# A graph network's last two layers: ScalarE scales the tile sums, GpSimd adds them to the nodes, the output leaves in five pieces

**Trace summary.** How to read it: one execution, slowest core, us unless ns; L and a number is a source line. 1 busy time by engine, 2 the same in 40 slices (tenths; PEclk the granted TensorE clock), 3 DMA queues, 4 the chain that set the end, 5 groups by cost and what they waited for, 6 DMA issues and landing times.

```text
span 1193.9 us, 32135 instructions
## 1 busy us (share of the span) xinstructions
PE 952.2 (80%) x12003; PEld 716.9 (60%) x12003; DVE 950.6 (80%) x1297; ACT 577.2 (48%) x1404; POOL 658.2 (55%) x446
## 2 busy tenths in 40 slices
PE   4986767788999999999994877777777288856884
PEld 3665547775454444444442677776777288855883
DVE  8988989996766666665656479999999759987986
ACT  6441138885110111110111277777777359956994
POOL 1018888888787887788788888899800000000000
PEclk9989776656999999999997588889898569997998
DMA  7663216654757756575663177777773599956992
GB/s 157 136 153 80 56 31 214 204 202 117 216 172 217 217 169 219 173 224 170 213 168 116 21 272 276 269 270 268 274 293 115 221 415 348 358 202 224 346 345 72
DMA packets 87992, 245.21 MB, mean 205 GB/s; under 512 B 38267, under 2 KB 39067, under 8 KB 87909
## 3 DMA queue, kind: packets, MB, share of 16 engines
q1 hardware_dynamic: 71700, 228.86, 53.9%
q10 hardware_dynamic: 2465, 13.60, 5.0%
q0 software_dynamic: 13744, 1.59, 4.1%
HBM read 176.60 MB, written 66.92 MB: 204 GB/s over the span
## 4 chain that ended last, share of the span: by engine, by line
PE 42%; DVE 31%; issue 16%; ACT 8%; ACTq 1%; DVEq 1%; DMA 0%; SPq 0%
PE ps L1734 25%; ACT arena L693 5%; PE ps L1514 4%; DVE arena L1000 4%; PE ps L1686 3%; DVE arena L1009 3%; PE ps L1540 2%; DVE arena L1086 2%; DVE arena L1014 2%; DVE h_room L1014 2%; PE ps L1465 1%; PE ps L1590 1%; DVE arena L1208 1%; DVE base_room L1236 1%; DVE hl_room L1236 1%
## 5 line engine op out<-in xcount | busy, mean ns | idle before, releaser
L621 POOL DMA_INDIRECT w_table<-wpa,slot_i x425 | 652.8, 1536 | 209.0 <-issue 209.0
L1734 PE MATMUL ps<-arena,hl_room 125*128 125x500 f16 (+1 forms) x1750 | 344.7, 353 | 2.8 <-DVE hl_room L1272 2.0
L1734 PEld LDWEIGHTS ps<-arena,hl_room 125*128 125x128 f16 x1750 | 155.5, 97 | 163.9 <-issue 5.4
L761 ACT ACTIVATE part_room<-ps 128x500 f16<-128x500 f32 (+1 forms) x70 | 38.0, 543 | 311.6 <-PE ps L1734 311.6
L1493 PE MATMUL ps<-arena 125*128 125x128 f16 (+1 forms) x1300 | 141.7, 239 | 58.6 <-ACT arena L667 53.9
L1281 DVE SCALAR_TENSOR_TENSOR part_room<-ps,part_room 128x500 f16<-128x500 f32 (+1 forms) x70 | 43.5, 621 | 123.3 <-ACT part_room L761 123.3
L1497 PE MATMUL ps<-arena 125*128 (+1 forms) x1300 | 136.9, 206 | 0.0
L667 ACT ACTIVATE arena<-ps 128x384 f32<-128x384 f32 x325 | 130.7, 506 | 7.2 <-PE ps L1497 5.4
L1493 PEld LDWEIGHTS ps<-arena 125*128 125x128 bf16 x1300 | 91.9, 105 | 63.5 <-ACT arena L667 51.2
L1497 PEld LDWEIGHTS ps<-arena 125*128 125x128 bf16 x1300 | 115.3, 109 | 0.4
L1514 PE MATMUL ps<-arena 125*128 125x64 f16 x1976 | 72.7, 197 | 36.9 <-DVEq L1370 19.0
(11 more groups left out here) (280 smaller groups left out, 1622.1 us busy)
## 6 DMA issues: line engine op xcount, KB each, us to landing
arena<-oht_table SPq DMA_DIRECT2D x38, 832.0 KB, 6.6
h_room<-slot_rows SPq DMA_DIRECT2D x50, 416.0 KB, 3.9
oht_table<-h_room SPq DMA_DIRECT2D x50, 416.0 KB
hl_room<-slot_rows SPq DMA_DIRECT2D x25, 832.0 KB
arena<-slot_rows SPq DMA_DIRECT2D x25, 832.0 KB, 4.7
arena<-ohs_table SPq DMA_DIRECT2D x25, 832.0 KB, 6.2
hl_room<-in_edge_attr_dram ACTq DMA_DIRECT2D x17, 750.0 KB
ohs_table<-xs_room SPq DMA_DIRECT2D x25, 448.0 KB
```

The lines of the kernel that those rows point to most:

```text
L621: pool.indirect_dma_start(w_table, bass.IndirectOffsetOnAxis(slot_i[:, u:u + 1], 0), wpa[:, u], None).then_inc(S[f"w_out{g % 2}"], 16)
L1734: last = pe.matmul(ps[:, c, 0:w], hl[0:P, u, s, :], adj[:, s, c * CH * P:c * CH * P + w], start=(s == 0), stop=(s == T - 1))
```

**Starting point.**

| | us |
|---|---|
| three runs | 1191.28, 1200.84, 1201.6 (median 1200.84) |
| the profiled execution, its own time | 1195.63 |
| its span in the profile | 1193.9 |
| granted TensorE clock over the span, as a share of full speed | 0.869 |
| TensorE matmuls busy | 952.2 (80%) |
| VectorE busy | 950.6 (80%) |
| ScalarE busy | 577.2 (48%) |
| GpSimd busy | 658.2 (55%) |

**Computes.**

```python
# layer 2: weighted mean of the neighbours, then linear maps
msg = h[src] * edge_weight[:, None]
neigh_sum = segment_sum(msg, dst, n)
deg = segment_sum(ones, dst, n)
x = x + h @ W_self.T + b_self + (neigh_sum / maximum(deg, 1)[:, None]) @ W_neigh.T + b_neigh
h = relu(layernorm(x))
# layer 3: gated sum of the neighbours, scaled by ci of the destination
msg = sigmoid(edge_attr_64 @ ps_w.T) * (h * node_vec1)[src]
x = x + segment_sum(msg, dst, n) * node_vec1_n2
```

**Modification.**

- ScalarE's tile copy in layers 2 and 3 multiplies by the factor of the node as it copies: `scale=` a [125, 1] column of `coef` (layer 2) or `norm` (layer 3), picked by the step. Layer 1's copy stays as it was.
- Both factors are computed by VectorE ahead of layer 2's `edge_layer` and announced by `factors_ready`, for which ScalarE waits; `norm`'s earlier content is no longer needed by then. The computations behind the loops go.
- VectorE's add of the halves (L1044) and `add_sums` of both layers go. GpSimd has a loop over the tiles in each layer instead (`add_sums(p)` on `pool`): it waits for the tile's copy and adds first the one half, then the other to the tile of `xs`, [125, 64] each, and the second add waits for the first. Both use the semaphore `l2_added` or `l3_added`.
- VectorE waits for all 50 adds of the layer before it goes on.
- The output is stored in five pieces by tiles, (0, 14), (14, 20), (20, 23), (23, 24), (24, 25), each over all 125 partitions as soon as its tiles are added.
- Eight semaphore names that only the `Else` branches use share the semaphore of a name that only the other branch uses. That adds no instruction.

```diff
--- before.py
+++ after.py
@@ -283,8 +283,10 @@
 
         class Sems(dict):
             def __missing__(self, name):
-                self[name] = sem(name)
+                self[name] = self[GENERAL[name]] if name in GENERAL else sem(name)
                 return self[name]
+        GENERAL = {"gen_step": "fast_step", "qk_step": "l1_step", "logit_ready": "l1_logit", "expd": "l1_exp",
+                   "g_ea_in0": "l1_row00", "g_ea_in1": "l1_row01", "idx_ready": "l1_first", "msg_ready": "l1_ohT"}
         S = Sems()
         block = ctx.enter_context(nc.Block())
         PASSES = ["deg"] + ["l0"] * K0 + ["l1", "l2", "l3"]
@@ -292,6 +294,7 @@
         GROUPS = {"l1": [2] * (C // 2), "l2": [6, 6, 6, 8], "l3": [6, 6, 6, 8]}
         BY_VEC, BY_ACT = 3, 1
         RING = 6
+        OUT_PIECES = [(0, 14), (14, 20), (20, 23), (23, 24), (24, T)]
 
 
 
@@ -541,7 +544,10 @@
                 load_one_hots("l2")
                 sp.wait_ge(S["l2_scat"], T + 2)
                 load_one_hots("l3")
-                store_out()
+                for a, b in OUT_PIECES:
+                    sp.wait_ge(S["l3_added"], 2 * b)
+                    sp.dma_start(out.rearrange("(t p) f -> p t f", p=P)[:, a:b], xs[:, a:b, :]).then_inc(S["out_in"], 16)
+                sp.wait_ge(S["out_in"], 16 * len(OUT_PIECES))
             with sp.Else():
                 sp.wait_ge(S["place_out"], 32)
                 sp.dma_start(g_src, src.rearrange("(p j) -> p j", p=P)).then_inc(S["g_in"], 16)
@@ -624,6 +630,18 @@
                 pool.wait_ge(S["w_out1"], 16 * SU * (J // SU // 2))
                 pool.wait_ge(S["l0_done"], 1)
                 pool.dma_start(wsl, w_table.rearrange("(r q) c -> r q c", r=L)).then_inc(S["wsl_in"], 16)
+
+                def add_sums(p):
+                    with pool.Fori(0, T) as t:
+                        x_tile = xs[:, bass.ds(t, 1), :]
+                        pool.wait_ge(S[p + "_sums"], t + 3)
+                        for i in range(2):
+                            if i:
+                                pool.wait_ge(S[p + "_added"], t * 2 + 1)
+                            pool.tensor_tensor(x_tile, x_tile, sums2[:, bass.ds(t, 1), i * D:(i + 1) * D], ALU.add
+                                               ).then_inc(S[p + "_added"], 1)
+                add_sums("l2")
+                add_sums("l3")
             with pool.Else():
                 pool.wait_ge(S["g_free"], 1)
                 pool.iota(node_i, pattern=[[1, N]], base=0, channel_multiplier=0).then_inc(S["g_pool"], 1)
@@ -650,7 +668,6 @@
 
                 groups = GROUPS[p]
                 ng = len(groups)
-                m1 = 2 * M1 if p == "l1" else 2 * D
                 if p == "l1":
                     act.sem_inc(S["l1_rows"], ng)
                 else:
@@ -700,8 +717,12 @@
                         act.activation(msg2[:, par, :, 0:D], msgf[:, par], ACT.Copy).then_inc(S[p + "_high"], 1)
                     if 4 in on:
                         act.wait_ge(S[p + "_scat"], s - 1)
-                        act.activation((sums if p == "l1" else sums2)[:, bass.ds(s - 4, 1), 0:m1], ps[0:P, RING + par, 0:m1].unsqueeze(1),
-                                       ACT.Copy).then_inc(S[p + "_sums"], 1)
+                        if p == "l1":
+                            act.activation(sums[:, bass.ds(s - 4, 1), :], ps[0:P, RING + par, 0:2 * M1].unsqueeze(1),
+                                           ACT.Copy).then_inc(S["l1_sums"], 1)
+                        else:
+                            act.activation(sums2[:, bass.ds(s - 4, 1), :], ps[0:P, RING + par, 0:2 * D].unsqueeze(1), ACT.Copy,
+                                           scale=(coef if p == "l2" else norm)[:, bass.ds(s - 4, 1)]).then_inc(S[p + "_sums"], 1)
                 tile_steps(act, body, *((LAST, 2) if p == "l1" else (5, 4)))
 
             def load_features(c):
@@ -810,6 +831,7 @@
                 std_of_var(4)
                 turned_h("l2", hT2, lambda t, n, b: act.activation(
                     parts2[:, t:t + n, 0, :], ps[0:P, b, 0:n * 2 * D].rearrange("p (t n) -> p t n", t=n)[:, :, D:], ACT.Copy))
+                act.wait_ge(S["factors_ready"], 1)
                 edge_layer("l2")
                 squares(2)
                 std_of_var(5)
@@ -1036,12 +1058,12 @@
                     tile_steps(vec, layer1)
                 else:
                     tile_steps(vec, layer23, 5, 4)
-                vec.wait_ge(S[p + "_sums"], T + 2)
                 if p == "l1":
+                    vec.wait_ge(S["l1_sums"], T + 2)
                     chain(vec.scalar_tensor_tensor(agg[:, 0:T, :], sums[:, :, 0:M1], HSCALE, sums[:, :, M1:], ALU.mult, ALU.subtract))
                     vec.sem_inc(S["l1_agg"], 1)
                 else:
-                    chain(vec.tensor_tensor(agg[:, 0:T, 0:D], sums2[:, :, 0:D], sums2[:, :, D:], ALU.add))
+                    vec.wait_ge(S[p + "_added"], 2 * T)
 
 
             vec.wait_ge(S["idx_in"], 64)
@@ -1359,9 +1381,10 @@
                 turned_h("l2", hT2, self_and_low)
                 vec.sem_inc(S["parts_ready"], 1)
                 vec.wait_ge(S["wsl_in"], 16)
+                vec.tensor_scalar(norm[:, :], cis[:, :], backs[0:P, 2:3], None, ALU.mult)
+                fast(vec.tensor_scalar(coef[:, :], rdeg[:, :], backs[0:P, 1:2], None, ALU.mult))
+                vec.sem_inc(S["factors_ready"], 1)
                 edge_layer("l2", fast)
-                fast(vec.tensor_scalar(coef[:, :], rdeg[:, :], backs[0:P, 1:2], None, ALU.mult))
-                add_sums()
 
 
                 layer_norm(2, cjs)
@@ -1369,9 +1392,6 @@
                 fast(vec.scalar_tensor_tensor(parts2[:, :, 1, :], h, fits[0:P, TOP_CJ:TOP_CJ + 1], parts2[:, :, 0, :], ALU.mult, ALU.subtract))
                 vec.sem_inc(S["parts_ready"], 1)
                 edge_layer("l3", fast)
-                fast(vec.tensor_scalar(coef[:, :], cis[:, :], backs[0:P, 2:3], None, ALU.mult))
-                add_sums()
-                vec.sem_inc(S["out_ready"], 1)
             steps[0], n_norms[0] = before
             with vec.Else():
                 gen = Chain("gen_step")
```

**Outcome.** Faster: a run takes 1.1% less time than it did.

Beside the kernel before, four runs each: 1184.92 us median (1184.81 to 1186.41) against 1200.53, a ratio of 0.989 with a 95% interval from 0.984 to 0.994 (the quotient of the two medians is 0.987). Both are faster; whether by more or by less than 1% is not decided, since the first interval holds both. The medians of both kernels wander by some microseconds between sets of runs: the kernel before had 1197.68 us over 19 runs and 1198.22 over 16. The predicted 10.6 us lies between the two differences of medians, 15.6 and 9.3 us; the predicted time of 1190.2 us lies 5.3 us above the first median and 1.3 us above the second.

The account below looks back on a forecast made before the run. ScalarE's closed step of 3.58 us was taken to bound the loops. Terms of -5.0, -9.0 and +3.4 us gave -10.6 us, from a median of 1200.84 to 1190.2 us, range 1180 to 1199.

Parts of the forecast that it names:

- The bound: Layers 2 and 3: ScalarE's closed step of 3.58 us a tile sets the pace, VectorE 0.01 us behind.
- the second rival: ScalarE's tile copy: scale column costs nothing, or the loads' stall takes all of it in; 1186.8 us, chance 17%.
- Scale column, +3.4 us: ScalarE's tile copies, layers 2 and 3: 0.09 us each, 4.1 us, less 0.7 us of layer 3's stall absorbed.
- Behind layer 2, -5.0 us: End of layer 2: VectorE's 5.88 us replaced by 0.90 us of GpSimd adds for tile 24.
- Behind layer 3, -9.0 us: Last copy to the end: 13.27 us become 4.30 us of adds, issue, landing and end.
- the third rival: End of layer 3: last piece waits behind earlier ones, gain 5.4 us instead of 9.0; 1193.8 us, chance 8%.
- The issue price: Output store: 0.37 us to issue the last piece of 125 packets, against 3.98 us for 3000 packets.
- Moved at no price: Ahead of layer 2's loop: two factor instructions under 0.25 us each cost nothing; 0.5 us without cover.
- GpSimd holding VectorE: Loops, first rival: adds delay VectorE; both 1212 us, chance 7%; one 1198 us, 8%. Expected VectorE first by 0.2 us.

Follow-up runs that it names:

- e3: The changed kernel without the scale column in ScalarE's tile copy, its factor left out of the result; ratio 0.992 against the kernel before.
- a1: The changed kernel as it is, timed again beside the kernel before; ratio 0.993, 1185.64 to 1192.93 us.
- e1: The kernel before with ScalarE's scale column and early factors; VectorE still adds behind each loop, output stored whole; median 1196.99 us, ratio 0.9991.
- e2: The changed kernel with one store of all 25 tiles behind the last add in place of five pieces; ratio 0.9991 against the kernel before.
- e5: The changed kernel with one store of all tiles, cut by partitions into 120 and 5; ratio 0.995 against the kernel before.
- e7: The changed kernel with tile 24 scaled and added by VectorE straight from PSUM in both layers; ratio 0.990 against the kernel before.
- e9: The changed kernel with the factor multiplied on GpSimd instead of in ScalarE's copy, and tiles 23 and 24 done by VectorE from PSUM; median 1183.86 us, ratio 0.988.
- e4: The changed kernel with a third GpSimd add, of 900 columns, between the two adds of each tile; 1212.22 us in one run.

**Why the prediction was right, point by point.**

- **The bound** was read rightly: ScalarE's closed step. Slowing the copy by 92 ns slowed the step by 92 ns, and e3 gave it back. That rules out the second rival, by which the column is hidden.
- **Scale column, +3.4 us.** 0.09 us a copy was right to 2 ns (0.351 against 0.259). The predicted parts were +2.07 in layer 2 and +1.4 in layer 3; from the first gather to the last copy's end the two loops grew by 2.22 and 1.63 us. That the stall of layer 3 would take in 0.7 us matches the excess of 0.6 in place of 1.3 in size, but the parts are others. The step of 4.67 us is gone whole, and the 0.6 us are new: the third step of layer 3 takes 3.96 us and every fourth one behind it about 3.74 in most of them, at the same places in the changed kernel, a1, e1, e2 and e5, and in none of before, e3, e7 and e9. What makes these steps longer is not shown. Since the excess also runs up to 3.0 us in other executions, one execution can't show that the slower step absorbed the stall; that this term came out is partly luck.
- **Behind layer 2, -5.0 us.** Measured -4.74. The add was sized at 0.30 and is 0.32. The hop from ScalarE's end to GpSimd's start was taken from VectorE (0.03 us) and is 0.28 us; between the adds it is 0.18 us, not 0.24. The chain is 1.14 us, not 0.90.
- **Behind layer 3, -9.0 us.** Measured -8.92: the adds cost 0.2 us more, while issue, landing and end were 3.25 us instead of 3.40 (SP waits 2.2 us instead of the 2.6 of the earlier trace rows). The last piece is issued 0.03 us after its add, so the third rival is out.
- **The issue price was right by luck.** The prediction read the earlier trace rows the wrong way round. The store of 120 partitions goes first, and it is the one with 3000 packets that was issued in 0.37 us, from 1186.56; the one of 5 partitions and 125 packets, right behind it, stood in its issue for 3.98 us while the first moved (a DMA share of 0.87 at 1188 us):

```profile
1186.97 3.98 SPq L480 DMA_DIRECT2D out_dram<-xs_room  x1
```

So an issue is not priced by its packets: e2's 3125 packets took 0.30 us, and in the changed kernel the long issue is that of the second piece (at 1168.17), behind 1750 packets (shortest, median and longest of the five, in ns). The last piece was issued in 0.26 us with no large store under way any more, and the first piece, which the prediction gave 2.3 us, in 0.32.

```profile
L549 SPq DMA_DIRECT2D out_dram<-xs_room x5: 262/273/3502, 1162.6 to 1181.4; - x5
```

- **Moved at no price.** The two factors took 0.23 us each, right behind parts_ready, with VectorE idle for 1.10 us after them:

```profile
970.31 0.23 DVE L1384 TENSOR_SCALAR norm<-cis,backs 125x25 f32<-125x25 f32 x1
970.45 0.23 DVE L1385 TENSOR_SCALAR coef<-rdeg,backs 125x25 f32<-125x25 f32 x1
```

- **GpSimd holding VectorE.** The order of starts that the prediction named is what held: VectorE first in all 46 pairs of an add and an L1055, in most steps 0.50 us ahead rather than 0.2, because of the longer hop, but only 0.12 us at the start of layer 3, which the prediction did not look at. e4 shows a price when GpSimd is first, 0.3 us a step with an add of 900 columns; what an add of 64 columns would cost then was not measured. The rule of the Trainium skill ("SBUF — State Buffer", "Who interferes with whom"), that a VectorE instruction with two SBUF inputs and a GpSimd one that reads SBUF block each other, is borne out by these runs: the add of 64 columns took 1.57 us beside L1055 (two SBUF inputs) and 0.32 beside L1050 (one in PSUM).
- **What it did not see.** The store in pieces was priced by how it ends, and that held, but the pieces' form, 125 partitions at once, halves the DMA rate. With a single piece (e2) that costs 4.6 us. With five pieces the last one lands in 2.2 us; what the form still costs there was not measured.
- **Against the runs.** The sum was made against one execution and carried to the median. The execution stood 5.2 us below the median then shown, and 2 to 3 us below the medians of 19 and 16 later runs. So the gain of 10.6 us is the prediction's own work (9.3 us in the profile, 9.3 us between the later medians), while the time of 1190.2 us also rests on a median of three runs that lay about 3 us above the later ones. Carried to 1198.22 us, the same gain gives 1187.6, against 1188.91 measured in that set.

Open: where the long steps in layers 2 and 3 come from in one execution and not in the other. They are 1.4 us in the kernel before's profiled execution and 4.4 in e1's, so they make a part of the spread of a kernel's runs, which is 5 to 11 us between the shortest and the longest time of a set of six or more. Those looked at sit in or right behind a stretch where the loads fill the DMA engines to 0.9 or more, and TensorE stands for 1.4 us (e9) to 3.0 us (e7, before 1046.38) in them without a named reason; but it also stands for 1.34 us in the ordinary step at 1004.54 of the changed kernel. That the loads are the cause is not shown, since no run changes them.

**What to carry to other kernels.**

Find the engine whose step is closed and price every change in nanoseconds per tile on it: here 92 ns for an operand ate 4 of 14 us, and moving the factor to the idle engine brought them back. Work that stands alone between two loops should go tile by tile to an idle engine, and the last tile to whichever engine is idle and nearest when it arrives. If that engine is GpSimd, look at which VectorE instructions with two SBUF inputs come due beside its work, and which of the two starts first: the second one waits, and VectorE has to be the first.

**What the runs showed of the hardware that had not been expected.**

- From the end of a ScalarE copy to the start of the GpSimd instruction that waits for it: 0.28 us (1068.31 to 1068.59), against 0.03 us to a VectorE instruction in the earlier trace rows.
- A two-input GpSimd add in fp32 takes 0.32 us for 64 columns and 1.69 us for 900, 1.6 ns for each further column, where the prediction estimated with 2.2.
- A blocked GpSimd instruction is shown as long, not as late: 1.57 us in place of 0.32. So is a VectorE one: 2.31 us in place of 1.89.
- A store from 125 partitions at once ran at 91 GB/s (e2), one from 120 and 5 at 180 to 182 (e5 and the kernel before).
- A DMA that follows a large store on SP's queue stands in its issue until the first has moved on: 3.98 us for 125 packets, against 0.30 us for 3125 with nothing ahead (e2).
